# Expert results of two mixture-of-experts stages: plain scatter and later sum against an accumulating scatter of weighted results

### Which function is being tuned?

```python
def _L0_ffn_ref(x, gate_w, w1, w2):
    gate_logits = jnp.einsum('bnd,ed->bne', x, gate_w)
    top_logits, top_idx = jax.lax.top_k(gate_logits, K)          # K = 2 of E = 8
    weights = jax.nn.softmax(top_logits, axis=-1)
    for e in range(E):
        w_e = jnp.sum(jnp.where(top_idx == e, weights, 0.0), axis=-1)
        h = jax.nn.relu(jnp.einsum('bnd,hd->bnh', x, w1[e]))     # 256 -> 1024
        out = out + w_e[..., None] * jnp.einsum('bnh,dh->bnd', h, w2[e])
    return out
def _L1_ffn_ref(x, gate_w, w1, b1, w2, b2, ln_g, ln_b):
    xf = _layernorm(x, ln_g, ln_b)
    probs = jax.nn.softmax(xf @ gate_w, axis=-1)
    dispatch_w, expert_idx = jax.lax.top_k(probs, TOP_K)
    combine = jnp.sum(jax.nn.one_hot(expert_idx, E) * dispatch_w[..., None], axis=1)
    for e in range(E):
        h = jax.nn.gelu(xf @ w1[e] + b1[e], approximate=False)
        out = out + combine[:, e:e + 1] * (h @ w2[e] + b2[e])
    return x + out
...
t = t + _L0_ffn_ref(_ln_t(t), ...)
...
t = t + _L1_ffn_ref(_ln_t(t), ...)
```

### What does the change do?

`tok` is stored to DRAM (`tok_d`) at the start of the blocks of each stage. VectorE multiplies each result by its slot's weight on the way into `yb`, and the scatter adds the rows to `tok_d` as it writes. The two halves of a pair block may hold the same token, so a pair is scattered in two parts, one after the landing of the other, each with the rows of the other half sent to dump rows. The weights of the slots are stored to DRAM (`w_d`) and gathered for each block. After the last scatter the tokens are loaded back from `tok_d` in four groups, and the sums on VectorE are gone. The last copies out of PSUM are shared out between ScalarE (even) and VectorE (odd).

```diff
@@ -54,6 +54,10 @@
     return ORDER[p] >= BIGS
 
 
+def scattered(p):
+    return 16 * (p + sum(is_pair(q) for q in range(p)))
+
+
 def entries_of(p):
     b = ORDER[p]
     return (BIGS + 2 * (b - BIGS), BIGS + 2 * (b - BIGS) + 1) if b >= BIGS else (b,)
@@ -93,7 +97,7 @@
 
 
 CONST_PARTS = [("ident", P), ("mean", P), ("before", P), ("ones", P), ("iota_p", P), ("iota_b", SLOT_BLOCKS),
-               ("gran", GRANULES), ("from_end", 2 * PAIRED), ("less", 2), ("iota_e", E), ("eye_c", CC), ("lt_e", E * E), ("steps", NT), ("tok_hi", TOPK * NT), ("tok_lo", TOPK * NT), ("dump1", 1), ("eps6", 1), ("eps5", 1), ("eps55", 1)]
+               ("gran", GRANULES), ("from_end", 2 * PAIRED), ("less", 2), ("iota_e", E), ("eye_c", CC), ("lt_e", E * E), ("steps", NT), ("tok_hi", TOPK * NT), ("tok_lo", TOPK * NT), ("dump1", 1), ("dump0", 1), ("low", 1), ("high", 1), ("eps6", 1), ("eps5", 1), ("eps55", 1)]
 
 
 def offsets(parts):
@@ -139,7 +143,8 @@
         std16, rs16, nb16 = (a[:, 0:NT] for a in (std2, rs2, nb2))
         gate_q = sb("gate_q", KC * E + 3 * E)
         idx_g = sb("idx_g", SLOT_BLOCKS, I32)
-        idx_s = sb("idx_s", SLOT_BLOCKS, I32)
+        idx_s = sb("idx_s", SLOT_BLOCKS + PAIRED, I32)
+        idx_w = sb("idx_w", SLOT_BLOCKS, I32)
         btab = sb("btab", GRANULES, I32)
         flag = sb("flag", 1, I32)
         tiny = sb("tiny", 4)
@@ -218,6 +223,7 @@
         onehot_i = blocks[:, 0:NT * P].bitcast(BF16).rearrange("p (a i) -> p a i", i=P)
         rt = [blocks[:, NT * P + i * P:NT * P + (i + 1) * P] for i in range(10)]
         OB = TOPK * NT * SLOT_BLOCKS
+        slot_w = rt[8][:, 0:SLOT_BLOCKS]
         onehot_b = shared[:, 0:OB].bitcast(BF16).rearrange("p (a v b) -> p a v b", v=2, b=SLOT_BLOCKS)
         in_block = shared[:, OB:OB + OB // 2].bitcast(BF16).rearrange("p (a b) -> p a b", b=SLOT_BLOCKS)
         raw_logits, prep_logits, mean_part = rt[6], rt[9], rt[7]
@@ -238,7 +244,6 @@
         cdst_at = 8 * CS + 2 * STACK
         cdst = arena[:, cdst_at:cdst_at + UNITS * HW].rearrange("p (u n) -> p u n", u=UNITS)
         pwa = arena[:, cdst_at + UNITS * HW:cdst_at + (UNITS + 1) * HW]
-        ysum = [arena[:, cdst_at + c * NT * C:cdst_at + (c + 1) * NT * C] for c in range(TOPK)]
         DG = K7 * ROWS2 * CC
 
         diag = [[(blocks[:, g * DG:(g + 1) * DG] if o == 0 else th[:, ((o - 1) * NCC + g) * DG:((o - 1) * NCC + g + 1) * DG])
@@ -252,7 +257,8 @@
         pad_d = nc.dram_tensor("pad_d", [NIMG * GSIDE * GSIDE * C], F32)
         cpad_d = [nc.dram_tensor(f"cpad_d{u}", [P, CS], F32) for u in PE_UNITS]
         th_d = [nc.dram_tensor(f"th_d{m}", [NTOK, C], F32) for m in range(2)]
-        y_d = [nc.dram_tensor(f"y_d{m}", [TOPK * NTOK + P, C], F32) for m in range(2)]
+        tok_d = [nc.dram_tensor(f"tok_d{m}", [NTOK + P, C], F32) for m in range(2)]
+        w_d = [nc.dram_tensor(f"w_d{m}", [TOPK * NTOK, 1], F32) for m in range(2)]
 
         def by_tile(v, q):
 
@@ -289,13 +295,14 @@
         s_dve, s_pool, s_taken = sem("dve_step"), sem("pool_step"), sem("wait_taken")
 
         s_w2, s_rows, s_rowso = sem("w2cur_loaded"), sem("hidden_rows"), sem("hidden_rows_out")
+        s_td, s_wl = sem("tokens_stored"), sem("slot_weights_loaded")
         s_w, s_yl = sem("experts_loaded"), [sem(f"results{g}_loaded") for g in range(NG)]
         M = []
         for m in range(2):
             d = {k: sem(f"{k}_{m}") for k in (
                 "stat", "std", "scale", "normed", "resid", "stored", "logits", "chosen", "exp",
                 "ranks", "onehots", "slots", "routed", "b2", "w1cur0", "w1cur1", "xd0", "xd1", "xT_ps", "xT", "h_ps", "hT",
-                "y_ps", "y", "y_stored", "summed") if m or k not in ("resid", "b2")}
+                "y_ps", "y", "y_stored") if m or k not in ("resid", "b2")}
             M.append(d)
         s_cst, s_cstd, s_csc, s_cn, s_ct, s_cto = sem("c_stats"), sem("c_std"), sem("c_scale"), sem("c_normed"), sem("c_turned"), sem("c_turned_out")
         s_cf, s_cfo, s_dg, s_cps, s_cpo = sem("fused_made"), sem("fused_out"), sem("diag_built"), sem("pe_conv"), sem("pe_conv_out")
@@ -304,7 +311,7 @@
         s_cv, s_h0, s_p0, s_h1, s_p1, s_h2, s_wo, s_cx = sem("dve_conv"), sem("h0_made"), sem("pw0_made"), sem("h1_made"), sem("pw1_made"), sem("h2_made"), sem("w_out_made"), sem("c_tokens")
         s_bo = sem("b_out_added")
         s_gw, s_gwo = sem("gate_products_made"), sem("gate_products_out")
-        s_ft, s_fo, s_out = sem("final_turned"), sem("final_out"), sem("out_stored")
+        s_ft, s_fo, s_out = sem("final_turned"), [sem(f"final_out{k}") for k in range(2)], sem("out_stored")
 
         def shifted_copies(eng, shifts, s_done):
             for d in shifts:
@@ -401,18 +408,22 @@
                 for p in range(2):
                     copies_for(p)
                 if m == 0:
+                    sp.wait_ge(s_tok, NT)
+                else:
+                    sp.wait_ge(M[1]["resid"], 1)
+                sp.dma_start(tok_d[m][0:NTOK, :].rearrange("(p t) c -> p (t c)", p=P), tok).then_inc(s_td, 16)
+                sp.dma_start(tok_d[m][NTOK:, :], tok[:, 0:C]).then_inc(s_td, 16)
+                if m == 0:
                     sp.wait_ge(M[0]["w1cur1"], 16)
                     sp.dma_start(shared[:, 0:WC_N], wc).then_inc(s_wc, 16)
                     sp.dma_start(shared[:, WC_N:WC_N + C], row_c.partition_broadcast(P)).then_inc(s_wc, 16)
                 for p in range(2, SLOT_BLOCKS):
                     copies_for(p)
 
-                sp.wait_ge(M[m]["y_stored"], 16 * SLOT_BLOCKS)
+                sp.wait_ge(M[m]["y_stored"], scattered(SLOT_BLOCKS))
+                rows = tok_d[m][0:NTOK, :].rearrange("(p t) c -> p t c", p=P)
                 for g in range(NG):
-                    for c in range(TOPK):
-                        rows = y_d[m][c * NTOK:(c + 1) * NTOK, :].rearrange("(p t) c -> p t c", p=P)
-                        sp.dma_start(ysum[c].rearrange("p (t c) -> p t c", t=NT)[:, g * GT:(g + 1) * GT], rows[:, g * GT:(g + 1) * GT]).then_inc(
-                            s_yl[g], 16)
+                    sp.dma_start(tok3[:, g * GT:(g + 1) * GT], rows[:, g * GT:(g + 1) * GT]).then_inc(s_yl[g], 16)
 
             sp.wait_ge(s_dcnr, 1)
             expert_weights(0)
@@ -432,7 +443,8 @@
 
             ov = out.rearrange("n (k p) s -> k p n s", p=P)
             for hf in range(2):
-                sp.wait_ge(s_fo, NT // 4 * (hf + 1))
+                for done in s_fo:
+                    sp.wait_ge(done, NT // 8 * (hf + 1))
                 tokens_ = slice(hf * BAND // 2, (hf + 1) * BAND // 2)
                 for k in range(KC):
                     for n in range(NIMG):
@@ -516,23 +528,40 @@
                 pool.wait_ge(s["stored"], 16)
                 if m == 1:
                     pool.dma_start(b2_sb, b2_row.partition_broadcast(P)).then_inc(s["b2"], 16)
+                pool.wait_ge(s["chosen"], 2)
+                pool.dma_start(w_d[m][:, :].rearrange("(c p t) o -> p c (t o)", c=TOPK, p=P), rt[8][:, 64:96].rearrange("p (c t) -> p c t", c=TOPK)).then_inc(s["stored"], 16)
+                pool.wait_ge(s["stored"], 32)
                 pool.wait_ge(s["routed"], 1)
 
                 def gather(p):
                     nc.gpsimd.indirect_dma_start(out=xd[p % 2], out_offset=None, in_=th_d[m][:, :],
                                                  in_offset=bass.IndirectOffsetOnAxis(ap=idx_g[:, ORDER[p]:ORDER[p] + 1], axis=0)).then_inc(s[f"xd{p % 2}"], 16)
 
+                def weights_of(p):
+                    if p:
+                        pool.wait_ge(s_wl, 16 * (SLOT_BLOCKS * m + p))
+                    nc.gpsimd.indirect_dma_start(out=slot_w[:, ORDER[p]:ORDER[p] + 1], out_offset=None, in_=w_d[m][:, :],
+                                                 in_offset=bass.IndirectOffsetOnAxis(ap=idx_w[:, ORDER[p]:ORDER[p] + 1], axis=0)).then_inc(s_wl, 16)
+
                 def scatter(p):
-                    nc.gpsimd.indirect_dma_start(out=y_d[m][:, :], out_offset=bass.IndirectOffsetOnAxis(ap=idx_s[:, ORDER[p]:ORDER[p] + 1], axis=0),
-                                                 in_=yb, in_offset=None).then_inc(s["y_stored"], 16)
+                    for i, column in enumerate((ORDER[p], ORDER[p] + PAIRED)[:1 + is_pair(p)]):
+                        if i:
+                            pool.wait_ge(s["y_stored"], scattered(p) + 16)
+                        nc.gpsimd.indirect_dma_start(out=tok_d[m][:, :], out_offset=bass.IndirectOffsetOnAxis(ap=idx_s[:, column:column + 1], axis=0),
+                                                     in_=yb, in_offset=None, compute_op=ALU.add).then_inc(s["y_stored"], 16)
 
                 gather(0)
                 pool.wait_ge(s["routed"], 2)
                 gather(1)
+                weights_of(0)
                 for p in range(SLOT_BLOCKS):
                     if p + 2 < SLOT_BLOCKS:
                         pool.wait_ge(s["xT_ps"], p + 1)
                         gather(p + 2)
```

(63 more changed lines are left out.)

### What does the profiler show before the change?

The page is one execution under the profiler, slowest core; times in us unless marked ns, Lnnn a source line. Parts: engine busy times, 40 slices in busy tenths (PEclk is TensorE's granted clock), DMA queues, the critical chain, the costliest instruction groups (busy, mean ns, idle before and its releaser), DMA issues.

```text
span 1128.4 us, 16437 instructions
## 1 busy us (share of the span) xinstructions
PE 940.0 (83%) x6070; PEld 731.5 (65%) x6070; DVE 480.5 (43%) x807; ACT 311.1 (28%) x790; POOL 294.5 (26%) x259
## 2 busy tenths in 40 slices
PE   7988648998529999999995498987179999999982
PEld 5566446776429898988884232225168989898962
DVE  2944799997750100010102599985901010001014
ACT  2344212210401111111111541002533434434431
POOL 5190049950012222222223130000022222222210
PEclk8977868999859999999997699889579999999995
DMA  3039910001985555455544089866955455545526
GB/s 145 0 59 133 143 31 1 2 1 37 419 333 200 216 186 208 175 211 217 189 182 157 7 251 209 179 176 243 399 199 213 173 220 188 202 170 217 187 99 228
DMA packets 38473, 191.92 MB, mean 170 GB/s; under 512 B 6548, under 2 KB 10004, under 8 KB 24852
## 3 DMA queue, kind: packets, MB, share of 16 engines
q1 hardware_dynamic: 27676, 153.97, 39.6%
q0 software_dynamic: 7792, 29.12, 9.1%
q10 hardware_dynamic: 2928, 7.78, 2.3%
HBM read 71.56 MB, written 20.16 MB: 81 GB/s over the span
## 4 chain that ended last, share of the span: by engine, by line
PE 72%; DVE 18%; DMA 4%; issue 3%; ACT 2%; SPq 0%; DVEq 0%; ACTq 0%; POOL 0%; POOLq 0%
PE PS L1557 22%; PE PS L1526 20%; DVE tokens L992 7%; PE PS L1638 6%; PE PS L1536 3%; PE PS L1468 2%; PE PS L1451 2%; DVE tokens L1254 2%; PE PS L1380 2%; PE PS L1373 2%; PE PS L1510 2%; PE PS L1480 1%; PE PS L1403 1%; PE PS L1607 1%; PE PS L1416 1%
## 5 line engine op out<-in xcount | busy, mean ns | idle before, releaser
L1557 PE MATMUL PS<-arena,blocks 128*128 (+1 forms) x1152 | 261.2, 380 | 2.2 <-DVE blocks L1234 1.3
L1526 PEld LDWEIGHTS PS<-blocks,tokens 128*128 128x128 f32 x1984 | 234.5, 195 | 10.2 <-ACT blocks L754 3.4
L1526 PE MATMUL PS<-blocks,tokens 128*128 128x128 f32 x1984 | 237.8, 279 | 3.8 <-DMA tokens<-arena 1.9
L1557 PEld LDWEIGHTS PS<-arena,blocks 128*128 128x128 f32 (+1 forms) x1152 | 204.7, 183 | 37.2 <-issue 4.6
L526 POOL DMA_INDIRECT y_d<-blocks,idx_s x72 | 71.3, 990 | 379.4 <-DVE blocks L1234 189.9
L1468 PE MATMUL PS<-ctab,tokens 128*128 128x128 f32 x800 | 108.1, 286 | 31.8 <-DVE tokens L992 29.2
L1468 PEld LDWEIGHTS PS<-ctab,tokens 128*128 128x128 f32 x800 | 90.4, 145 | 49.5 <-DVE tokens L992 49.4
L1234 DVE TENSOR_TENSOR blocks<-PS,tokens 128x256 f32<-128x256 f32 (+1 forms) x41 | 17.4, 424 | 240.4 <-PE PS L1557 201.0
L1229 DVE COPY blocks<-PS 128x256 f32<-128x256 f32 x36 | 15.3, 424 | 241.7 <-PE PS L1557 202.6
L992 DVE TENSOR_TENSOR tokens<-arena,PS 128x1024 f32<-128x1024 f32 x100 | 113.4, 1210 | 0.6 <-ACT PS L671 0.6
L769 ACT ACTIVATE blocks<-PS,b_sb 128x128 f32<-128x128 f32 (+1 forms) x328 | 84.1, 385 | 18.5 <-PE PS L1546 18.1
(11 more groups left out here) (259 smaller groups left out, 1154.4 us busy)
## 6 DMA issues: line engine op xcount, KB each, us to landing
tokens<-arena SPq DMA_DIRECT2D x77, 1024.0 KB, 4.7
arena<-in_ex SPq DMA_DIRECT2D x16, 2048.0 KB, 21.5
arena<-cpad_d SPq DMA_DIRECT2D x40, 304.0 KB, 10.5
arena<-y_d SPq DMA_DIRECT2D x16, 512.0 KB, 7.6
shared<-arena SPq DMA_DIRECT2D x5, 1024.0 KB, 6.2
cpad_d<-arena ACTq DMA_DIRECT2D x6, 722.0 KB, 9.1
th_d<-tokens POOLq DMA_DIRECT2D x2, 2048.0 KB, 15.4
arena<-tokens ACTq DMA_DIRECT2D x20, 128.0 KB, 5.7
```

Source lines behind the costliest of these rows:

```text
L1526: ins = T.matmul(h[:, j * P:(j + 1) * P], w1cur[p % 2][:, k * HID + j * P:k * HID + (j + 1) * P], xT[:, k], start=(k == 0), stop=(k == KC ...
L1557: ins = T.matmul(PS[0:n, 5, 0:C], hT[p % 2][:, j, 0:n], arena[:, bass.ds(expert * EW + (KC * HID + j * C), C)], start=(j == 0), stop=(j == ...
```

### What were the times without the change?

| | before |
|---|---|
| median of 3 runs | 1132.28 us (1129.17 to 1133.4) |
| the profiled execution's own time | 1130.19 us |
| span of its trace | 1128.4 us |
| TensorE matmuls busy | 940.0 us (83%) |
| VectorE busy | 480.5 us (43%) |
| ScalarE busy | 311.1 us (28%) |
| GpSimd busy | 294.5 us (26%) |
| mean DMA traffic | 170 GB/s |
| chain that ended last | PE 72%, DVE 18%, DMA 4%, issue 3%, ACT 2% |

### What was predicted before the run?

TensorE was taken to pace the expert stages, a chain from last result through scatter, load, sums and turns the ends; -14 - 9 + 9 + 1.5 = -12.5 us gave 1120 us, range 1108 to 1135.

### Faster or slower?

The kernel now needs 0.54% more time.

| | before | after |
|---|---|---|
| median of 15 runs | 1129.38 us (1126.74 to 1136.91) | 1135.64 us (1129.3 to 1144.29) |
| profiled span | 1128.4 us | 1133.9 us |
| GpSimd busy | 294.5 us | 427.5 us |
| VectorE busy | 480.5 us | 472.9 us |
| TensorE busy | 940.0 us | 944.2 us |

The ratio of after to before is 1.0054, with a 95% interval from 1.003 to 1.0078: the change makes the kernel about 6 us slower, where 12 us faster were forecast.

A forecast was written before the change was run, and what follows sets the result against it.

The forecast's parts named there:

- The sums and half of the load go: Behind the expert stages: without VectorE's sums, loading 2 MB not 4, saves 14 us, then 9 at the end.
- An accumulating scatter takes 1 us more than a plain one: Each accumulating scatter reads before writing, taken as 1 us more; with serial scatters, 9 us added over both stage ends.
- A pair's two scatters and the extra multiply fit into TensorE's slack: Inside the stages: a pair's two scatters, 6.8 us, and the multiply fit roughly 11 us until TensorE needs the result bank.
- The case for a slower kernel: If scatters land in 5.5 us, ten pairs stall TensorE 2 to 3 us each, ends lose 9: 1145 us; slower 0.14.
- Weight gathers fit into GpSimd's idle time: Inside the expert stages: gathering slot weights for each block fits GpSimd's idle time, no cost counted.
- The token store and its contention: At each stage's start: storing 2 MB of tokens and contending with weight copies adds 1 to 2 us.

### Why was the prediction wrong?

**The main cause.** By the two profiles the change saves 24.5 us behind the two expert stages and loses 28 us to its scatters, 12 at the stages' ends and 16 within their blocks, and 2 us elsewhere. It was forecast 12 us faster and came out 6 us slower, 1135.6 against 1129.4 us. The part that was missed is the 16 us in the blocks. They need three things together: an accumulating scatter (3.7 to 3.9 us from issue to landing when it is issued away from a copy, against 2.4 for a plain one), two of them in series for a pair block (one that holds slots of two experts), and the 1 MB copy of weights that each block starts. With any one of them taken away the blocks fall back to within 2.1 us of the time before: 272.6 and 273.2 us with plain scatters, 273.5 and 272.3 with one scatter for a pair, 271.6 and 273.0 with the copies cut to an eighth, against 271.4 and 272.7 before and 275.9 and 284.5 with the change. The whole kernel then takes 1116, 1114 and 1118 us.

**Step by step.**

- *The sums and half of the load go: 14 us after the first stage and 9 at the end.* Right: 14.3 and 10.2 us. The chain went over to normalisation and to TensorE's turns, as forecast.
- *An accumulating scatter takes 1 us more than a plain one.* Nearly right where nothing else moves: 3.75 against 2.41 us, 1.34 us more. With three in series at each end (the last pair's two and the last block's one) the tails cost 5.9 and 6.0 us where 9 in all were forecast, so this term was 3 us too small; 2 of these are the longer scatters (6 times 0.34 us).
- *A pair's two scatters and the extra multiply fit into TensorE's slack, so the blocks keep their pace.* This is the step that failed. The sum of two undisturbed scatters, put at 6.8 us, was held against 11 us until TensorE needs the bank of the results again. Undisturbed, the two took 7.9 us (1048.66 to 1056.52 us of the profile), and with small weight copies they do fit: 271.6 and 273.0 us for the blocks. What it left out is that the scatters' lengths depend on when they start. Before, a scatter was issued 4.4 us after the block's weight copy, when that was nearly done. Behind a pair it comes at most half a microsecond after a copy or up to one microsecond before the next, and takes 5.1 to 8.0 us. With the result's way to the scatter that is about the block's 7.25 us or more, so the next is just as late: behind one pair of the second stage four in a row took 6.62, 5.13, 7.96 and 7.69 us.
- *The case for a slower kernel took scatters of 5.5 us throughout and gave 1145 us.* It expected TensorE to stall behind the pairs, as it did. The size was near for the scatters beside a copy, but the others stay at 3.8 us, so a part of the blocks only was hit. Its sum is also too low: 1145 us counts 9 us for the two ends together, while three scatters of 3.1 us more make 9 us for each end, which with its ten stalls of 2 to 3 us gives 1149 to 1159 us.
- *Weight gathers fit into GpSimd's idle time.* Right as far as the loss in the blocks goes: without them the kernel took 1133.5 us, ratio to before 1.002 (0.9992 to 1.0049) against 1.0054 (1.003 to 1.0078) with them, and the blocks lost no less. A cost of some 4 us isn't excluded.
- *The token store and its contention, 1 to 2 us.* Not contradicted: in the first stage the third up product started 1.2 us later relative to the first. The first itself came 0.8 us later, which is less than it moves among the profiles of the changed kernels (331.3 to 337.9 us).

**How the lateness reaches TensorE.** In part over the bank of the results in PSUM, in part over the row gathers: these stand behind the scatter in GpSimd's program and are stretched by the same copies, from a median of 2.8 us to 3.8 and at most 8.5. In the second stage TensorE waited 4.7 us for gathers and 4.0 us for results (none and 1.3 us before the change), and after a wait of 2.57 us the granted clock was 0.70 for the next 5.7 us, with a down product of 5.19 instead of 3.46 us. A second buffer for the results, used in turn, took the waits for results down to 1.7 us and left those for gathers at 4.4; the kernel took 1134.1 us, ratio 1.0031 (0.9999 to 1.0063). So the single buffer isn't the cause of more than a few us.

**Scatter and copy on the same DMA engines.** The Trainium skill, page "DMA: Bandwidth & Descriptors", section "SWDGE vs HWDGE vs iDMA", says that software and hardware descriptor queues feed different queues inside each DMA engine and that the engine takes them in turn. The trace agrees in kind: GpSimd's scatters are stretched beside the sync engine's copies, from 3.8 to between 5.1 and 8.0 us, and with copies an eighth in size their median in the first stage is 3.9 us and the longest 5.3 us. The same section ties accumulation in a DMA to GpSimd; all accumulating scatters here are issued there, and no run here tried another engine.

**What stays open.** How much of the stretch is bandwidth and how much the turn-taking of queues was not measured. The loss in the blocks also differs from stage to stage and from execution to execution: in the profiles it is 4.5 and 11.8 us with the change, 15.4 and 7.0 without the weight gathers. So the 16 us are those of one execution. The changed kernel's runs spread from 1129 to 1144 us, those before the change from 1127 to 1137 us; whether the collisions make the difference was not followed further.

### What carries over to other kernels?

A transfer off the critical path has a phase as well as a length: before it is made longer or doubled, look at what large transfer starts next to it and whether a late start puts the two on top of each other, since a serial chain near the period of the loop then stays late. Price the burst (here the pair's two scatters), not the average, and price it beside the traffic that it would meet. Work moved out of a tail into a loop is only free if the loop's queue keeps its order and its distance.

### What did the runs show of the hardware?

- An accumulating scatter of 128 rows of 1 KB took 3.6 to 3.9 us from issue to landing when no large copy was issued near it, the plain one 2.4 us; GpSimd was busy for 1615 ns issuing it, for 1000 ns with the plain one in the same place.
- Beside a 1 MB copy between SBUF places, issued at most 0.5 us after it or 1 us before it, the accumulating scatter took 5.1 to 8.0 us; issued 1 us after it, 4.6 us (4.56 and 4.58 on the chain of the first stage); issued 1.9 us after it, 3.72 us, as if it weren't there. Plain scatters took up to 4.8 us in the kernel before and 5.3 us in the changed kernel with plain scatters, row gathers of the same size up to 8.5 us.
- After TensorE had stood for 2.57 us, its granted clock was 0.70 over the next 5.7 us, and a down product of 3.46 us took 5.19 us.
- Accumulation adds packets but no bytes: the software queue had 18512 packets and 30.51 MB with it, 10640 packets and 30.51 MB with plain scatters, 96 more for each of the 82 scatters.
